# Token encoder with update and expert stage: next weights at the turn's head, finer update signals, nine adds on GpSimd

**Profiler page.** The page is one execution under the profiler, slowest core; times in us unless marked ns, Lnnn a source line. Parts: engine busy times, 40 slices in busy tenths (PEclk is TensorE's granted clock), DMA queues, the critical chain, the costliest instruction groups (busy, mean ns, idle before and its releaser), DMA issues.

```text
span 866.7 us, 12755 instructions
## 1 busy us (share of the span) xinstructions
PE 653.9 (75%) x3871; PEld 465.7 (54%) x3871; DVE 692.1 (80%) x1717; ACT 318.1 (37%) x824; POOL 496.6 (57%) x526
## 2 busy tenths in 40 slices
PE   5486767687776767776776677677668888999997
PEld 4374566466655655654575556556556654433321
DVE  6697988797888788887977897889779779978644
ACT  1143225223321431242224134222332337776774
POOL 4677777777777777777777777777775000000000
PEclk9588988989699997999989799899997999999999
DMA  6243343334333433343343334333332000235665
GB/s 223 86 158 104 104 153 107 103 105 155 103 103 103 151 105 105 111 144 106 106 151 105 106 103 153 106 105 103 105 106 86 1 1 0 56 95 131 166 166 144
DMA packets 32863, 95.86 MB, mean 111 GB/s; under 512 B 9788, under 2 KB 10776, under 8 KB 31560
## 3 DMA queue, kind: packets, MB, share of 16 engines
q0 software_dynamic: 24896, 67.35, 26.0%
q1 hardware_dynamic: 7728, 28.01, 11.1%
q10 hardware_dynamic: 216, 0.22, 0.1%
HBM read 93.03 MB, written 2.51 MB: 110 GB/s over the span
## 4 chain that ended last, share of the span: by engine, by line
POOL 54%; issue 19%; PE 17%; DVE 7%; DMA 1%; POOLq 1%; ACT 0%; SPq 0%; DVEq 0%
POOL gath L894 54%; PE b_kv L561 3%; PE b_v L573 3%; PE b_aux L602 2%; PE b_w L602 1%; PE b_smp L573 1%; DMA xref<-x_ref 1%; PE b_kv L371 1%; PE b_aux L582 1%; PE b_aux L527 1%; PE b_aux L549 1%; DVE gathw L1581 1%; PE b_aux L537 0%; PE b_aux L520 0%; DVE ho L1477 0%
## 5 line engine op out<-in xcount | busy, mean ns | idle before, releaser
L894 POOL DMA_INDIRECT gath<-x_pairs,row x512 | 486.7, 951 | 163.4 <-issue 155.7
L1581 DVE TENSOR_TENSOR gathw<-gath,b_w 128x512 f32<-128x512 f32 x256 | 158.5, 680 | 97.2 <-DMA gath<-x_pairs,row 96.7
L1083 PE MATMUL b_smp<-w_early,gathw 128*128 128x128 f32 x1024 | 165.3, 315 | 81.2 <-DVE gathw L1581 81.2
L1083 PEld LDWEIGHTS b_smp<-w_early,gathw 128*128 128x128 f32 x1024 | 133.1, 160 | 126.3 <-DVE gathw L1581 118.2
L1094 PE MATMUL b_kv<-w_late,smpT 128*128 128x128 f32 x512 | 118.3, 318 | 101.7 <-DVE h_all L1483 97.6
L1094 PEld LDWEIGHTS b_kv<-w_late,smpT 128*128 128x128 f32 x512 | 90.5, 221 | 119.4 <-issue 104.3
L1134 ACT ACTIVATE smpT<-b_smp 128x512 f32<-128x512 f32 x64 | 38.2, 597 | 180.6 <-PE b_smp L1083 180.4
L1477 DVE TENSOR_REDUCE ho<-av 128x64 f32<-128x512 f32 x66 | 63.9, 968 | 0.0
L1095 PE MATMUL b_v<-w_late,smpT 128*128 128x128 f32 x256 | 60.3, 325 | 0.0
L1269 ACT ACTIVATE prob<-score 128x64 f32<-128x64 f32 x64 | 16.4, 256 | 106.9 <-DVE score L1488 106.9
L1095 PE MATMUL b_kv<-w_late,smpT 128*128 128x128 f32 x256 | 53.5, 293 | 0.0
(11 more groups left out here) (420 smaller groups left out, 1210.7 us busy)
## 6 DMA issues: line engine op xcount, KB each, us to landing
gathw<-rout_out SPq DMA_DIRECT2D x48, 256.0 KB, 4.9
xref<-x_ref SPq DMA_DIRECT2D x9, 1024.0 KB, 5.4
gath<-x_pairs,row POOLq DMA_INDIRECT x512, 2.7
tokens_out<-h_all SPq DMA_DIRECT2D x8, 256.0 KB, 2.0
w_late<-late SPq DMA_DIRECT2D x1, 2025.5 KB, 11.0
gathw<-rout_out SPq DMA_DIRECT2D x6, 192.0 KB, 4.3
w_early<-early SPq DMA_DIRECT2D x1, 424.0 KB, 3.5
rout_out<-xref ACTq DMA_DIRECT2D x8, 24.0 KB
```

The costliest lines, as they stand in the source:

```text
L894: pool.indirect_dma_start(dst, None, table, bass.IndirectOffsetOnAxis(ap=index.bitcast(U32), axis=0), engine_sem=index_used).then_inc(done ...
L1083: last = pe.matmul(b_smp[:, j * 128:(j + 1) * 128], gathw[:, c % 2, k, j * 128:(j + 1) * 128], ident, is_transpose=True, start=(k == 0), s ...
L1581: dve.tensor_tensor(gathw[:, c % 2, :, j * 128:(j + 1) * 128].rearrange("p k (n c) -> p n k c", n=2), gath[:, c % RING, two, :].rearrange( ...
```

**Starting point.**

| what | value |
| --- | --- |
| time, median of 3 runs | 872.96 us (869.72 to 874.61) |
| the profiled execution: its time, its span | 868.65 us, 866.7 us |
| TensorE, VectorE, ScalarE, GpSimd busy | 75%, 80%, 37%, 57% of the span |
| GpSimd's gathers (L894) | 512, 951 ns each; idle before them 163.4 us, 155.7 of it issue |
| GpSimd's one wait for another engine (rows from VectorE, L1402) | 7.7 us |
| last gather ends | 666.4 us |
| first z1 product of the last stage starts | 711.28 us |
| last product ends, end of the span | 862.3 us, 866.7 us |

**Task.**

```python
h = concat([tok(x), txt(x_txt, ...)], axis=1)
# attn: one step of an optimiser on a two-layer residual MLP, then its use
xn = layernorm(h); keys, queries, values = xn @ Wk, xn @ Wq, xn @ Wv
gWs, gbs = grad(sum(alr * mean((lmm(Ws, bs, keys) - values) ** 2)))     # over all tokens
nWs = p * (1 - LR * WD) - LR * g / (sqrt(g * g) + EPS)                  # nbs likewise
h = h + lmm(nWs, nbs, queries)              # lmm: twice z = z + silu(z @ W + b)
# ffn: router (softmax, best 2 of 6), six experts of three layers, weighted sum
h = h + ffn(layernorm(h))
```

**Modification.** Loop: the second half of the row numbers, the copy of the weights and the step of the row base stand at the head of the turn that uses them, and no longer at the end of the turn before (for the first image: no longer ahead of the loop). Update: the products of the weight sums and of the bias sums have a signal and a bank each; a filler product is gone; the bias part follows the first layer's weights; the last image's q is made after hq and no longer ahead of the gradients; the waits for the reads of q and hq stand at the banks' next users. Last stage: the nine additions h1 are done by GpSimd, VectorE waits for them at s2, and the lists of rounds of all three engines are new.

```diff
         DVE_ROUNDS (PE_ROUNDS and ACT_ROUNDS are reordered too)
-  -1: s1 0, h1 0, k1 0, s1 1, k1 1, s1 2, h1 1, s2 0, h2 0, k1 2, s1 3, s2 1, k1 3, ev 0, h2 1, h1 2, s2 2, h2 2, s1 4, ns 0, ev 1, h1 3, u2 0, k1 4, ev 2
-   1: s2 3, h2 3, ns 1, s1 5, k1 5, la 0, u2 1, sh 0, h1 4, s2 4, ev 3, h2 4, h1 5, s2 5, ...
+  -1: s1 0, k1 0, s1 1, k1 1
+   1: s1 2, k1 2, s2 0, h2 0, s1 3, k1 3, s2 1, h2 1, s1 4, k1 4, s2 2, h2 2, ev 0, ns 0, s2 3, h2 3, ev 1, u2 0, s1 5, k1 5, s2 4, ev 2, ns 1, ev 3, h2 4, u2 1, ...
...
+        def phase3_gpsimd(pool):
+            for s in range(SLOTS):
+                pool.wait_ge(s1_done, s + 1)
+                pool.tensor_tensor(h_of(s), h_of(s), SI[s % SETS][:, 0:width(s)], ALU.add).then_inc(h1_done, 1)
...
             transpose4(b_v[1], T["dz1"]).then_inc(made("dz1t"), 1)
-            pe.wait_ge(read("v"), LAST_SLOT)
-            mm(v, par("mq"), T["uT"]).then_inc(made("q"), 1)
             pe.wait_ge(read("k1t"), LAST_SLOT)
...
+                if b == 1:
+                    last.then_inc(made("gsum"), 1)
             for b in range(2):
-                last = pe.matmul(b_aux[1][:, 128:130], par("stacks")[:, b * 128:(b + 1) * 128], grad[:, 256:258],
+                last = pe.matmul(b_v[1][:, 128:130], par("stacks")[:, b * 128:(b + 1) * 128], grad[:, 256:258],
                                  start=(b == 0), stop=(b == 1), skip_group_check=True)
-            last.then_inc(made("gsum"), 1)
-            keep_busy(1)
+            last.then_inc(sem("gsum_bias"), 1)
...
             last.then_inc(made("hq"), 1)
-            pe.wait_ge(read("q"), LAST_SLOT)
-            pe.wait_ge(read("hq"), LAST_SLOT)
+            pe.matmul(b_v[0][:, :], par("mq"), T["uT"][:, :], start=True, stop=True).then_inc(made("q"), 1)
             pe.wait_ge(updated, 1)
...
-            link(dve.tensor_copy(grad2[:, 0:130], b_aux[1][:, 0:130]))
-            ratio(bs, gb)
+            step(dve.tensor_copy(grad2[:, 0:C], b_aux[1][:, 0:C]))
+            dve.wait_ge(sem("gsum_bias"), 1)
+            dve.tensor_copy(gb, b_v[1][:, 128:130]).then_inc(sem("gsum_bias_read"), 1)
...
             place_blocks(0, w1, updated)
+            dve.wait_ge(sem("gsum_bias_read"), 1)
+            ratio(bs, gb)
             move(bs, gb)
...
                     if name == "s2":
                         dve.wait_ge(k1_done, n)
+                        dve.wait_ge(h1_done, n)
...
-                if name == "h1":
-                    step(dve.tensor_tensor(h_of(s), h_of(s), si, ALU.add))
...
+                dve.wait_ge(issued_b, i + PRIME)
+                rows_live(1, now)
+                dve.wait_ge(weighed, i * (PAIRS * CHUNKS) + 2 * PRIME)
+                step(dve.tensor_copy(wts[:, :, :].rearrange("p n k -> p (n k)"),
+                                     wts_next[:, :, :, :].rearrange("p n a b -> p (n a b)")))
+                dve.wait_ge(rows_b, i + (PRIME + 1))
+                step(dve.tensor_scalar(row_base[:, :], row_base[:, :], float(H * W), None, ALU.add))
+                sync()
                 for r in range(CHUNKS):
                     weigh(r)
...
                     if r == 7:
-                        step(dve.tensor_copy(wts...))
-                        dve.wait_ge(issued_b, i + (PRIME + 1))
-                        rows_live(1, now)
-                        dve.wait_ge(rows_b, i + (PRIME + 2))
-                        step(dve.tensor_scalar(row_base...))
                         mlp_round(r, now, slot(i))
```

More of the change, by code:

```diff
@@ L236, in build @@
         LAST, y_last = UNITS - EPAIRS, e1_bank[:, 0:COLS]
[L238 to L253, removed]
-                     22: ([], [], [("r3", 8)])}
@@ L255, in build @@
[L255 to L269, removed]
@@ new lines, in build @@
+        PE_ROUNDS = {-1: ([("z1", 0), ("z1", 1), ("z1", 2), ("z1", 3), ("z2", 0), ("z1", 4), ("z2", 1), ("z2", 2), ("ce", 0), ("z2", 3), ("ce", 1), ("z1", 5), ("va", 0), ("ce", 2), ("va", 1), ("rb", 0), ("z2", 4), ("va", 2), ("ce", 3), ("rh", 0), ("va", 3), ("z2", 5), ("z1", 6), ("z1", 7), ("rb", 1), ("rb", 2), ("lg", 0), ("rh", 1), ("ce", 4), ("ce", 5), ("z1", 8), ("va", 4), ("z2", 6), ("lg", 1)], [], []),
+                     0: ([("rh", 2)], [("lg", 2)], [("va", 5)]),
+                     1: ([], [], [("r3", 0), ("z2", 7)]),
+                     2: ([], [("rb", 3), ("rb", 4), ("rh", 3)], []),
+                     3: ([], [("lg", 3)], []),
+                     4: ([("rh", 4), ("z2", 8), ("lg", 4)], [("ce", 6), ("rb", 5)], []),
+                     5: ([], [], [("r3", 1), ("va", 6), ("rh", 5), ("r3", 2), ("lg", 5)]),
+                     6: ([], [("ce", 7), ("ce", 8)], []),
+                     7: ([], [], [("va", 7)]),
+                     9: ([("va", 8)], [("r3", 3), ("r3", 4)], []),
+                     10: ([], [], [("rb", 6)]),
+                     11: ([("rb", 7)], [], []),
+                     12: ([("rb", 8), ("rh", 6)], [("rh", 7)], []),
+                     13: ([("rh", 8)], [], []),
+                     14: ([("lg", 6)], [("lg", 7)], [("lg", 8)]),
+                     15: ([], [], [("r3", 5)]),
+                     18: ([], [("r3", 6)], []),
+                     19: ([], [("r3", 7)], []),
+                     22: ([], [], [("r3", 8)])}
@@ new lines, in build @@
+        ACT_ROUNDS = {-1: ([("g1", 0), ("g1", 1), ("g1", 2), ("g2", 0), ("g1", 3), ("g2", 1), ("g1", 4), ("g2", 2), ("sq", 0), ("uc", 0), ("g2", 3), ("sq", 1), ("uc", 1), ("g1", 5), ("sq", 2), ("g2", 4), ("uc", 2), ("sq", 3), ("rc", 0), ("uc", 3), ("g2", 5), ("g1", 6), ("g1", 7), ("sq", 4), ("uc", 4), ("ex", 0), ("sq", 5), ("rc", 1)], [], []),
+                      0: ([("g1", 8), ("uc", 5), ("rc", 2)], [], []),
+                      1: ([("ga", 0), ("g2", 6)], [], []),
+                      2: ([("rt", 0), ("g2", 7)], [("ex", 1)], []),
+                      3: ([("rc", 3)], [("rc", 4), ("g2", 8)], []),
+                      5: ([("ga", 1), ("sq", 6), ("uc", 6)], [("rt", 1)], [("rc", 5), ("ex", 2), ("rt", 2)]),
+                      6: ([], [], [("sq", 7), ("uc", 7), ("sq", 8), ("uc", 8)]),
+                      8: ([("ga", 2)], [], []),
+                      9: ([], [], [("rt", 3)]),
+                      10: ([("rt", 4)], [], []),
+                      12: ([("rc", 6)], [("rc", 7)], []),
+                      13: ([], [("rc", 8)], []),
+                      14: ([], [], [("ex", 3)]),
+                      15: ([], [], [("rt", 5)]),
@@ L270, in build @@
                       17: ([], [("ga", 3)], []),
-                      19: ([("rt", 6)], [], []),
+                      18: ([], [("rt", 6)], []),
                       21: ([], [], [("rt", 7)]),
                       24: ([], [("rt", 8)], [])}
[L274 to L286, removed]
@@ new lines, in build @@
+        DVE_ROUNDS = {-1: ([("s1", 0), ("k1", 0), ("s1", 1), ("k1", 1)], [], []),
+                      1: ([("s1", 2), ("k1", 2), ("s2", 0), ("h2", 0), ("s1", 3), ("k1", 3), ("s2", 1), ("h2", 1), ("s1", 4), ("k1", 4), ("s2", 2), ("h2", 2), ("ev", 0), ("ns", 0), ("s2", 3), ("h2", 3), ("ev", 1), ("u2", 0), ("s1", 5), ("k1", 5), ("s2", 4), ("ev", 2), ("ns", 1), ("ev", 3), ("h2", 4), ("u2", 1), ("s2", 5), ("h2", 5), ("la", 0), ("u2", 2), ("sh", 0), ("s1", 6), ("k1", 6), ("be", 0), ("ev", 4), ("la", 1)], [], []),
+                      2: ([("s1", 7), ("se", 0), ("k1", 7), ("we", 0), ("la", 2), ("ev", 5)], [], [("ns", 2), ("sh", 1), ("u2", 3), ("u2", 4), ("s1", 8), ("k1", 8), ("be", 1), ("la", 3)]),
+                      3: ([], [], [("la", 4)]),
+                      4: ([], [("s2", 6), ("h2", 6), ("se", 1), ("s2", 7), ("we", 1), ("u2", 5), ("h2", 7)], [("s2", 8), ("ev", 6)]),
+                      5: ([("h2", 8)], [("la", 5), ("sh", 2), ("be", 2)], []),
+                      7: ([], [], [("se", 2)]),
+                      8: ([], [], [("we", 2), ("ev", 7)]),
+                      9: ([("ev", 8)], [("ns", 3)], []),
+                      10: ([], [], [("u2", 6)]),
+                      11: ([], [], [("u2", 7), ("u2", 8)]),
+                      14: ([("la", 6)], [], []),
@@ L287, in build @@
                       15: ([("la", 7), ("la", 8), ("sh", 3)], [("be", 3)], []),
-                      16: ([], [], [("se", 3)]),
+                      17: ([("se", 3)], [], []),
                       18: ([("we", 3)], [], [])}
@@ L305, in build @@
         y_done, stored, updated = sem("y_done"), sem("stored"), sem("updated")
+        s1_done, h1_done = sem("s1_done"), sem("h1_done")
         updated_deep, updated_bias = sem("updated_deep"), sem("updated_bias")
@@ L428, in last_slot_scalar @@
             moved("k1t", b_aux[1])
+            act.wait_ge(made("hq"), LAST_SLOT)
+            copy(h_all[:, IMAGES, :], b_w[:, :]).then_inc(read("hq"), 1)
             act.wait_ge(made("q"), LAST_SLOT)
             copy(q_all[:, IMAGES, :], b_v[0][:, :]).then_inc(read("q"), 1)
-            act.wait_ge(made("hq"), LAST_SLOT)
-            copy(h_all[:, IMAGES, :], b_w[:, :]).then_inc(read("hq"), 1)
```

(32 more changed lines are left out.)

**Forecast.** GpSimd's gathers were taken to bound the image loop, and TensorE the last stage from 731 us on. Gains of 0.7 (last turn), 0.8 (update) and 1.7 us (last stage) sum to 3.2 us: 869.8 us, range 865 to 874.

**Effect.** Run time went up by 1.1%.

The changed kernel takes 879.79 us (median of 6 runs, 878.54 to 882.99) against 872.43 us of the kernel before on the same chip: ratio 1.0108 (95% interval 1.0089 to 1.0128; the two medians alone give 1.0084), slower by about 1%. A second comparison gave 880.21 against 871.61 us, ratio 1.0097 (1.0066 to 1.0127). The profiled execution took 878.73 us, with a span of 876.6 us: 9.9 us more than the span before. That is more than the medians differ, since the profiled execution of the kernel before was a fast one.

The account below looks back on a forecast made before the run.

Parts of the forecast that it names:

- Nine additions of 0.68 us leave VectorE, four of them, 2.6 us, shorten its chain; I count 1.7 us gained: Last stage: TensorE bound from 731 us on, so only the four additions ahead shorten VectorE's chain; 1.7 us gained.
- The rival: Last stage: VectorE held while GpSimd adds; six early adds cost 3.1 us, new waits as much; about 878 us; one in four.
- The half-clock stretch may vanish or move; I count nothing: Last stage: the half-clock stretch of 3.7 us might vanish or move; nothing counted for it.
- The loop keeps its length: Image loop: GpSimd's back-to-back gathers set the pace and VectorE idles 1.58 us, so moving weight copy and row work changes nothing.
- 0.7 us at the last turn and 0.8 us in the update: Last turn: moved operations leave VectorE's path, 0.7 us gained; update: q no longer ahead of gradients, sums released earlier, 0.8 us.

**Why the prediction was wrong.**

The forecast was 869.8 us, 3.2 us faster; measured were 879.79 us, 7.4 us slower than before on the same chip.

**The main cause.** The kernel is slower because one stretch of the last stage, from the first z1 product to the first expert product, grew from 33.1 to 40.8 us: 7.7 of the 9.9 us by which the profiled span grew. Moving the nine h1 additions to GpSimd was to shorten this very stretch. Three things make that up, roughly, each priced from one profile of a run. First, VectorE was not freed: it stood still while GpSimd added. Six of its operations took 1.49 to 1.76 us in place of 0.56 to 0.69, 6.2 us more, where the additions that had gone were worth 4.0 us; net this cost the stretch 2.0 us (37.0 against 35.0 us, both at full clock). Second, the new order of rounds cost 2.0 us: with the additions alone put back on VectorE the stretch was still 35.1 us, at as little half clock as before the change. Third, TensorE ran about 10 us at half clock in place of 3.3 us, and holding the clock up throughout with filler products took 3.8 us off the stretch.

With the additions alone put back on VectorE the kernel took 873.93 us, ratio 1.0037 to the kernel before in place of 1.0097. That does not single the additions out: with the old order of rounds alone put back the ratio was 1.0038, and with the weights' copy alone put back at the turn's end 1.0038. Each step taken back alone gives about half of the loss or more, so the costs do not simply add up.

**"Nine additions of 0.68 us leave VectorE, four of them, 2.6 us, shorten its chain; I count 1.7 us gained": the step that failed.** It priced what VectorE stops doing, and not what it then waits for: in place of 1.7 us gained the stretch lost about 2.0 us by it. The additions moved alone, in the old order, made the kernel slower by 0.44% (874.13 us). The rival was named, one chance in four, with six early additions and a time of about 878 us. That was near, in part by luck: its sum had nothing for the half clock, the order or the loop. Its price of an addition, a gather's 0.95 us, was too low: one alone took 1.27 us, and 1.77 us with its own wait. The Trainium skill ("SBUF — State Buffer", "two separate sides") says that a GpSimd operation that reads SBUF and a VectorE operation with two SBUF inputs shut each other out for a whole instruction; the trace agrees, with a swish of 1.76 us that ends 0.55 us behind the addition. The Trainium skill ("GPSIMD Engine Reference", "Elementwise — side-by-side cycle accounting") has GpSimd about twice as slow as VectorE in such an addition; 1.27 against 0.68 us agrees. The rule on two SBUF inputs deserved more than one chance in four: nearly every VectorE operation around the additions has them.

**"The half-clock stretch may vanish or move; I count nothing": wrong as well.** The half clock grew from 3.3 to about 10 us, behind a TensorE that idled longer. With filler products in that idle time the clock stayed at 1.00, the stretch fell from 40.8 to 37.0 us and the time from 880.21 to 876.33 us. What made the half clock longer is not settled. The five profiles with the additions on GpSimd and no fillers have 10.0 to 10.6 us of it. Of the three with the additions on VectorE and no fillers, two have 3.3 and 3.5 us and one has 13.6 us.

**The new order of rounds was counted as nothing.** With the additions on GpSimd and the old order the kernel took 874.80 us, ratio 1.0038. With the new order, the additions on VectorE and the weights' copy back at the turn's end it still took 875.66 us, ratio 1.0049. So the additions and the order cost about 0.4% each, and the two together with the moved copy about 1%. The 2.0 us of the new order named above include the additions' later place, right ahead of s2; the two were not told apart.

**"The loop keeps its length": wrong by 1.2 to 2.4 us.** The reasoning on VectorE's spare time was right, it waits for gathers before and after. What it left out is that VectorE can lengthen a gather. With the copy gone from the turn's end, the gradient product t_dz comes earlier and is under way when a gather starts, in seven of eight turns, and that gather took 1.34 in place of 0.95 us. GpSimd paces the loop, so this was paid in full: the last gather ended at 668.75 us, and with the copy back at the tail at 666.43 us. That t_dz and not the copy is the cause follows from 59 long gathers in ten traces; no run moved t_dz by itself.

**"0.7 us at the last turn and 0.8 us in the update": about right, and lost again.** From the last gather to the first z1 product the kernel before took 44.9 us, and the changed kernel with fillers or with the old order 43.7 us, 1.2 us less. The changed kernel's own profiles show 44.7 and 45.3 us, with a half-clock stretch near 693 us that those two lack. Part of the last turn's gain turned into a wait, as VectorE now reaches its next product of the keys before they are made (timeline, changed kernel):

```profile
678.51 0.69 DVE L1477 TENSOR_TENSOR qk<-b_kv,qry 128x512 f32<-128x512 f32 x1 [0.75 <-PE b_v L1112]
```

**What stays open.** Why the same last stage, with the same 5.1 us of idle TensorE, had 3.5 us of half clock in one profile and 13.6 us in another, and so whether the held VectorE is what lengthened the half clock; and why each step taken back alone gains so much, where the additions and the copy taken back together left the kernel 4.7 us over the one before and the additions alone 3.0 us.

**What to carry to other kernels.**

An idle engine is no free engine: before moving an elementwise operation with two SBUF inputs from VectorE to GpSimd, price it at about 1.0 us of a held VectorE (here 0.8 to 1.1 us for each float32 addition of 128x384 or 128x512, more than the 0.56 to 0.69 us that it saves), and move it only where VectorE has idle time to lose. Where TensorE's work is bound by a chain on another engine, count what the granted clock does after the idle time too: here it cost more than the holding itself. And in a loop paced by GpSimd's gathers, look at which VectorE operation is under way when a gather starts, not only at whether VectorE has time.

**What the runs showed of the hardware that was not expected.**

- Each engine can hold the other up: GpSimd's additions took 1.27 us alone and 1.77 us where a VectorE operation was under way, and VectorE's operations 1.4 to 1.8 us in place of 0.56 to 0.69. An integer operation of 128x6 with a single input was held as well, 1.13 us in place of 0.17.
- A gather's issue on GpSimd is not always 0.95 us. Where a VectorE operation of 0.69 us with two SBUF inputs was under way at its start it took 1.29 us (0.47 us of the operation left) to 1.47 us (0.65 us left). A like operation that started 0.5 us into a gather left it at 0.95 us.
- Adding 13 products of 0.43 us to TensorE made the kernel 3.9 us faster: the granted clock stayed at 1.00 in the stretch where it had been 0.87.
